# Two-layer adapter network with top-2 routing: one gather for the adapter rows, a bias on a spare row, a reordered middle and tail, and a third product in three rounded passes

### What is the reference?

```python
# layer 0, condition: one shared W, low-rank rows chosen by batch entry
c0 = x @ W.T + b + 2.0 * (x @ lora_As[map0[b]]) @ lora_Bs[map0[b]]
# layer 0, experts: logits = c0 @ Wr.T, softmax over the top 2 of 4
x = x + sum_e gate_e * (c0 @ A_e.T) @ B_e.T * 4.0
# layer 1, condition: a whole 512x512 weight chosen by batch entry
y = x @ weight[map1[b]].T
# layer 1, experts: logits = y @ W_gate.T, top 2 of 8
x = x + y @ W_base.T + b_base + sum_e w_e * (y @ A_e.T) @ B_e.T
```

### What was edited?

1. The eight loads of adapter rows become one indirect load by GpSimd, from row indices computed on VectorE.
2. The bias is no longer spread by `q0_seed`. It is written into a spare row of `own_lora`, against a column of ones in `h0`.
3. There are two warm-up products in place of three, and the head is loaded in three pieces.
4. `y` of entry 1 gets a bank of its own. `q0_lora(1)` moves ahead of the second half of `y_plain(0)`.
5. GpSimd starts `mix1l` only after the products of routing unit 1 (`hw0_ready` 6).
6. Entry 2 of the `y` product goes from `y_plain` to `y_product`, with its splits on ScalarE and VectorE, ahead of `route1(0)` on VectorE.
7. In the tail, `mix_second` of entry 6 goes behind the first part of entry 7; `yT_low(7)` goes ahead of `route1(6)`; the last output is finished and stored in two halves.

```diff
-    WARM = 3
+    WARM = 2
...
-        y_ps = bank[0]
+        y_ps = [bank[2] if b == 1 else bank[0] for b in range(NB)]
...
+            for c, (c0, c1) in enumerate(HEAD):
+                sp.dma_start(head[:, c0:c1], head_dram[:, c0:c1]).then_inc(head_in[c], 16)
...
             load_x(0)
+            sp.wait_ge(slots_in, 16)
+            sp.wait_ge(idx_ready, 1)
             load_x(1)
...
-            pool.wait_ge(slots_in, 16)
-            load_lora(pool, "pool")
...
+            pool.wait_ge(idx_ready, 1)
+            nc.gpsimd.indirect_dma_start(lora[:], None, lora_dram, bass.IndirectOffsetOnAxis(ap=idx[:, 0:1], axis=0)
+                                         ).then_inc(lora_in, 16)
...
+            pool.wait_ge(hw0_ready, 6)
             for c in range(2):
                 pool.wait_ge(mix1_hi, c + 1)
...
             y_copy(1)
+            cond_hi(2, 0)
+            cond_hi(2, 1)
+            x_hi(2)
...
+            dve.wait_ge(sidx_in, 16)
+            nc.vector.scalar_tensor_tensor(idx[:], sidx[:, 0:1], float(R), sidx[:, 1:2], ALU.mult, ALU.add
+                                           ).then_inc(idx_ready, 1)
...
+            for row, (b0, b1) in zip(BROW, UNIT):
+                nc.vector.tensor_copy(own_lora[row:row + 1, b0:b1], biasq_ps[row:row + 1]
+                                      .rearrange("p (a q) -> p a q", a=1).to_broadcast([1, b1 - b0, Q0])
+                                      ).then_inc(own_bias, 1)
...
             x1_pair(1)
+            cond_lo(2, 0)
+            cond_lo(2, 1)
+            x_lo(2)
             route1(0)
...
             finish(NB - 3)
+            yT_low(NB - 1)
             route1(NB - 2)
-            yT_low(NB - 1)
...
-            def q0_seed(u):
-                pe.wait_ge(biasq_ready, 1)
-                j = q0_ps[u].shape[1]
-                mm(q0_ps[u][:, :, R:R + 2 * Q0], ident, biasq[:].rearrange("p (a q) -> p a q", a=1)
-                   .to_broadcast([T, 2 * j, Q0]), start=True, stop=False, skip_group_check=True)
...
-                    if b >= 1:
+                    if b >= 2:
                         pe.wait_ge(y_ready, b)
...
-            q0_batch(7, range(0, 2))
+            q0_batch(7).then_inc(x0_done, 1)
             for c in range(2):
                 delta0_half(0, c)
-            q0_batch(7, range(2, 4)).then_inc(x0_done, 1)
+            h0_transpose(1)
             y_plain(0, 0)
-            h0_transpose(1)
+            q0_lora(1)
             y_plain(0, 1)
-            q0_lora(1)
             y_plain(1, 0)
             y_transpose(0)
             y_plain(1, 1)
...
-                if b == 1:
-                    y_plain(2, 0)
-                else:
-                    y_product(b + 1, 0)
+                y_product(b + 1, 0)
                 hw_transpose(b - 1)
                 y_transpose(b)
...
-            mix_first(NB - 2)
-            y_transpose(NB - 1)
-            mix_second(NB - 2)
+            mix_first(NB - 2, amid=lambda: y_transpose(NB - 1))
...
+            mix_second(NB - 2)
+            hw_transpose(NB - 2)
             mix_second(NB - 1)
...
-            low_rank(NB - 1)
+            low_rank(NB - 1, each=True)
```

More of the change, by code:

```diff
@@ L58, in adaln_ffn_kernel @@
         base0 = head[:, C_BASE:C_BASE + K * D].rearrange("p (k d) -> p k d", k=K)
-        slots = sb("slots", [1, 2 * NB], i32)
+        sidx = sb("sidx", [P, 2], i32)
+        idx = sb("idx", [P, 1], i32)
+        slots = sb("slots", [1, NB], i32)
         lora = sb("lora", [NB * R, 2 * D])
@@ L63, in adaln_ffn_kernel @@
         yTf = warm[:].rearrange("p (k t) -> p k t", k=K)
-        biasx = loraBT
-        biasq = sb("biasq", [T, Q0])
+        BROW = (2 * R, 0)
+        biasx = sb("biasx", [P, K, BROW[0] + 1])
         own_lora = sb("own_lora", [P, NB, Q0])
@@ L129, in adaln_ffn_kernel @@
         outB_ps = [bank[4][:, 0:CB], bank[7][:, 0:CB]]
+        sidx_in = sem("sidx_in")
         slots_in = sem("slots_in")
-        head_in = [sem(f"head_in{c}") for c in range(2)]
+        idx_ready = sem("idx_ready")
+        lora_in = sem("lora_in")
+        HEAD = [(0, C_BASE + D), (C_BASE + D, C_BASE + 3 * D), (C_BASE + 3 * D, C_BASE + 4 * D)]
+        head_in = [sem(f"head_in{c}") for c in range(len(HEAD))]
         x_in = [sem(f"x_in{j}") for j in range(NP)]
@@ L143, in adaln_ffn_kernel @@
         biasq_done = sem("biasq_done")
-        biasq_ready = sem("biasq_ready")
+        own_bias = sem("own_bias")
         loraAT_done = sem("loraAT_done")
@@ L197, in adaln_ffn_kernel @@
         out_ready = sem("out_ready")
+        stored_last = [sem(f"stored_last{c}") for c in range(2)]
         stored = [sem(f"stored{s}") for s in range(2)]
[L200 to L207, removed]
         block = ctx.enter_context(nc.Block())
@@ L225, in load_cond @@
             def load_cond(b):
-                s = sp.value_load(slots[0:1, NB + b:NB + b + 1], min_val=0, max_val=cond1_dram.shape[0] - 1)
-                if b in (3, 4, 5):
+                s = sp.value_load(slots[0:1, b:b + 1], min_val=0, max_val=cond1_dram.shape[0] - 1)
+                if b in (3, 4):
                     sp.wait_ge(y_done, b - 2)
-                elif b >= 6:
-                    sp.wait_ge(cond1_lo, 2 * (b - 5))
+                elif b >= 5:
+                    sp.wait_ge(cond1_lo, 2 * (b - 4))
                 sp.dma_start(cond1f[b % 3][:], cond1_dram[bass.ds(s, 1)].rearrange("s p k n -> p (s k) n")
@@ L238, in _ @@
             load_x(0)
+            sp.wait_ge(slots_in, 16)
+            sp.wait_ge(idx_ready, 1)
             load_x(1)
-            for c in range(2):
-                sp.dma_start(up0f[c * U0:(c + 1) * U0], up0_dram).then_inc(up0_in, 16)
             load_x(2)
             load_x(3)
+            sp.dma_start(up0f[:], up0_dram).then_inc(up0_in, 16)
             load_cond(0)
@@ L249, in _ @@
             sp.dma_start(up1f[:], up1_dram).then_inc(up1_in, 16)
-            sp.wait_ge(pads_set, 3)
+            sp.wait_ge(pads_set, 7)
             for row in (U0, U0 + 32):
@@ L261, in _ @@
             load_cond(7)
+            sp.wait_ge(out_ready, 2 * NB - 1)
+            sp.dma_start(out_dram[NB - 1, :, 0:OA], out_sb[1][:, 0:OA]).then_inc(stored_last[0], 16)
         @block.gpsimd
@@ L265, in _ @@
             TT = nc.gpsimd.tensor_tensor
-            pool.wait_ge(slots_in, 16)
-            load_lora(pool, "pool")
-            nc.gpsimd.memset(h0[0][:], 0.0).then_inc(pads_set, 1)
-            nc.gpsimd.memset(h0[1][:], 0.0).then_inc(pads_set, 1)
+            pool.wait_ge(idx_ready, 1)
+            nc.gpsimd.indirect_dma_start(lora[:], None, lora_dram, bass.IndirectOffsetOnAxis(ap=idx[:, 0:1], axis=0)
+                                         ).then_inc(lora_in, 16)
+            for u in range(2):
+                nc.gpsimd.memset(h0[u][:], 0.0).then_inc(pads_set, 1)
             pool.wait_ge(pads_set, 2)
+            for u in range(2):
+                nc.gpsimd.memset(h0[u][:, BROW[u] // R, 0:1], 1.0).then_inc(pads_set, 1)
+            pool.wait_ge(pads_set, 4)
             nc.gpsimd.memset(biasf[U0:2 * U0], 0.0).then_inc(pads_set, 1)
@@ L274, in _ @@
             nc.gpsimd.memset(hw0Tb[U0:2 * U0].bitcast(fp32), 1.0).then_inc(pads_set, 1)
-            pool.wait_ge(pads_set, 5)
+            pool.wait_ge(pads_set, 7)
             pool.wait_ge(up0_hi, 1)
@@ L313, in h0_copy @@
                 act.wait_ge(x0_done, u + 1)
-                act.wait_ge(pads_set, 2)
+                act.wait_ge(pads_set, 4)
                 for p in range(2):
@@ L329, in _ @@
             left_fold(0)
-            act.wait_ge(up0_in, 32)
-            copy(up0h[:], up0f[:]).then_inc(up0_hi, 1)
             h0_copy(0)
             h0T_copy(0)
+            act.wait_ge(up0_in, 16)
+            copy(up0h[:], up0f[:]).then_inc(up0_hi, 1)
             def cond_hi(b, half):
@@ L338, in cond_hi @@
                     act.wait_ge(cond1_in[b % 3], 16 * (b // 3 + 1))
-                    if b >= 5:
+                    if b >= 4:
                         act.wait_ge(y_done, b - 1)
@@ L425, in _ @@
             y_copy(NB - 1)
+            yT_hi_copy(NB - 1)
             store(NB - 3)
-            yT_hi_copy(NB - 1)
             exp1(NB - 2)
@@ L432, in _ @@
             store(NB - 2)
-            store(NB - 1)
+            act.wait_ge(out_ready, 2 * NB)
+            act.dma_start(out_dram[NB - 1, :, OA:D], out_sb[1][:, OA:D]).then_inc(stored_last[1], 16)
             for p in range(2):
-                act.wait_ge(stored[p], 16 * (NB // 2))
+                act.wait_ge(stored[p], 16 * (NB // 2 - p))
+            for c in range(2):
+                act.wait_ge(stored_last[c], 16)
         @block.vector
@@ L512, in route0 @@
                 for p in range(2):
[L513 to L517, removed]
+                    if nb == 2:
+                        TT(hw0[:, b0 + p].rearrange("p c (e r) -> p c e r", r=R),
+                           q[:, 0, p, E0:Q0].rearrange("p (a e r) -> p a e r", a=1, r=R)
```

(70 more changed lines are left out.)

34 lines of the change are left out of this document (12 added, 22 removed).

### Where does the old version spend its time?

One profiled execution on the slowest core, in us unless ns is written; L12 is line 12 of the kernel. 1 busy time (PEld: TensorE's weight loads), 2 busy tenths in 40 slices (PEclk: granted clock), 3 DMA queues, 4 the chain that ended last, 5 costly groups with the idle time before them and its releaser, 6 DMA issues.

```text
span 104.7 us, 1681 instructions
## 1 busy us (share of the span) xinstructions
PE 96.1 (92%) x564; PEld 79.9 (76%) x564; DVE 62.3 (59%) x195; ACT 34.9 (33%) x70; POOL 13.4 (13%) x18
## 2 busy tenths in 40 slices
PE   3999999999649999996999999999999999999950
PEld 1468999994215659566988998998998998999940
DVE  1100062742395037999799689978968964456860
ACT  0040341012080292672078058148238303221010
POOL 0480035000058036300000000000000000000000
PEclk9999999999995999999999999999999999999995
DMA  2999999999985069004994391020011002020004
GB/s 46 378 247 272 304 386 419 425 407 416 329 346 241 0 206 394 6 3 135 415 383 175 56 391 59 0 82 18 0 52 48 6 19 81 3 100 0 0 27 174
DMA packets 4606, 18.46 MB, mean 176 GB/s; under 512 B 628, under 2 KB 628, under 8 KB 3574
## 3 DMA queue, kind: packets, MB, share of 16 engines
q1 hardware_dynamic: 3284, 15.94, 41.6%
q10 hardware_dynamic: 1250, 2.29, 6.1%
q0 software_dynamic: 64, 0.13, 0.9%
HBM read 16.26 MB, written 2.10 MB: 175 GB/s over the span
## 4 chain that ended last, share of the span: by engine, by line
PE 83%; DVE 8%; issue 4%; ACT 1%; DVEq 0%
PE bank L714 8%; PE bank L778 7%; PE bank L780 7%; PE bank L779 7%; PE bank L664 6%; PE bank L636 5%; PE bank L730 4%; PE bank L725 4%; PE bank L772 3%; PE bank L646 3%; PE bank L785 3%; DVE xT L554 2%; PE bank L760 2%; PE bank L732 2%; PE bank L727 2%
## 5 line engine op out<-in xcount | busy, mean ns | idle before, releaser
L778 PE MATMUL bank<-mix1h,yTh 128*128 128x256 f32 (+1 forms) x52 | 16.2, 311 | 0.0
L780 PE MATMUL bank<-mix1h,yTl 128*128 128x256 f32 (+1 forms) x52 | 16.1, 309 | 0.0
L779 PE MATMUL bank<-mix1l,yTh 128*128 128x256 f32 (+1 forms) x52 | 16.0, 307 | 0.0
L714 PE MATMUL bank<-cond1f,xT 128*128 128x512 f32 x24 | 12.7, 656 | 2.4 <-issue 2.4
L532 DVE TENSOR_TENSOR cond1l<-cond1f,cond1h 128x1024 fp32r<-128x1024 f32 x10 | 12.2, 1222 | 1.1 <-ACT cond1h L342 0.8
L342 ACT CAST cond1h<-cond1f 128x1024 fp32r<-128x1024 f32 x10 | 10.5, 1048 | 0.0
L778 PEld LDWEIGHTS bank<-mix1h,yTh 128*128 128x128 f32 x52 | 9.8, 189 | 0.0
L779 PEld LDWEIGHTS bank<-mix1l,yTh 128*128 128x128 f32 x52 | 9.8, 189 | 0.0
L780 PEld LDWEIGHTS bank<-mix1h,yTl 128*128 128x128 f32 x52 | 9.8, 188 | 0.0
L714 PEld LDWEIGHTS bank<-cond1f,xT 128*128 128x128 f32 x24 | 4.5, 208 | 6.5 <-issue 6.5
L382 ACT ACTIVATE ex<-low 128x8 f32<-128x8 f32 x8 | 1.7, 209 | 23.3 <-DVE low L481 23.3
(11 more groups left out here) (110 smaller groups left out, 187.5 us busy)
## 6 DMA issues: line engine op xcount, KB each, us to landing
cond1f<-cond_dram SPq DMA_DIRECT2D x8, 1024.0 KB, 5.8
xT<-xT_dram SPq DMA_DIRECT2D x4, 512.0 KB, 6.6
xn<-xn_dram SPq DMA_DIRECT2D x4, 512.0 KB, 6.1
out_dram<-out_sb ACTq DMA_DIRECT2D x8, 256.0 KB, 2.0
mix1f<-mix_dram SPq DMA_DIRECT2D x1, 784.0 KB, 12.6
head<-head_dram SPq DMA_DIRECT2D x1, 768.0 KB, 5.8
mix1f<-mix_dram SPq DMA_DIRECT2D x1, 512.0 KB, 13.4
head<-head_dram SPq DMA_DIRECT2D x1, 502.0 KB, 3.8
```

Source lines behind the costliest of these rows:

```text
L714: last = mm(y_ps[:], xT[:, b, k], cond1f[b][:, k], start=k == 0, stop=k == K - 1)
L778: mm(ps, yTh[b % 2][:, k], h[:, k], start=k == 0, stop=False, skip_group_check=True)
L779: mm(ps, yTh[b % 2][:, k], l[:, k], start=False, stop=False, skip_group_check=True)
L780: return mm(ps, yTl[b % 2][:, k], h[:, k], start=False, stop=k == K - 1, skip_group_check=True)
```

### How fast was the old version?

| what | value |
|---|---|
| median of 3 runs | 105.94 us |
| profiled execution, its own time | 106.41 us |
| its span in the profile | 104.7 us |
| TensorE (PE) busy | 96.1 us, 92% |
| VectorE (DVE) busy | 62.3 us, 59% |
| ScalarE (ACT) busy | 34.9 us, 33% |
| GpSimd (POOL) busy | 13.4 us, 13% |
| share of the chain that ended last | PE 83%, DVE 8%, issue 4%, ACT 1% |
| granted TensorE clock, 30 to 35 us | 0.66 of full; 1.00 in every other 5 us stretch to 100 us |
| one `y_plain` matmul record, 128x512 | 656 ns mean, two records for each product of the source |
| one `y_product` matmul, 128x512 | 392 to 415 ns mean, one record each |
| one subtraction for `x1l` on VectorE | 684 ns mean |

### What was predicted before the run?

TensorE, with 83% of the chain, was taken to set the end, through the first low-rank product's start and the tail. 2.9 - 0.4 + 0.7 = 3.2 us off 105.9 us gave 102.7 us, range 100.7 to 104.9 us.

### Did it help?

The edit cost 12.5% of the run time.

The changed kernel took 118.72 us (median of 4 runs, 117.98 to 119.93) against 106.09 us for the kernel before on the same chip. The ratio is 1.125, with a 95% interval from 1.108 to 1.142: clearly slower, where 102.7 us had been forecast. Executions of one kernel fall into faster and slower ones: the ratio is of the faster ones alone (that of the two medians is 1.119), and the profile of the changed kernel is of its slowest run, 119.93 us.

What follows compares the result with a forecast made beforehand.

Steps and rivals of the forecast that it cites:

- The step that failed: At the start, before the first low-rank products: gathered rows landing no earlier than 9.5 to 10 us, so 1.8 of 2.8 us counted.
- The rival: Slow side: gather 4 us late, clock at half for two stretches at the VectorE gaps, about 107 us; chance of slower 0.03.
- it took off 0.4 us: TensorE's three gaps of about 1.5 us each: the clock may fall again as after the 2.43 us wait; 0.4 us off.
- A second step: First stage, from adapter-row transposes to first plain `y` product: no change was named there, counted as 0 us.
- the middle: Entry 1 no longer waits for entry 0's copy: idle 2.43 us gone, half-clock stretch and slow transposes save some 1.7 us.
- The start: Before the adapter rows: one warm-up product (1.8 us) and the seed products (about 1 us) go; 1.8 us counted.
- the third product: Entry 2: three subtractions on VectorE before `route1(0)` cost 3.1 us; about 1 us shorter on TensorE, counted as nothing.
- The tail: End of the kernel: TensorE's work stays the same, halving the last output saves about 0.7 us.

### Why was the prediction wrong?

**The main cause is the gather of the adapter rows, issued beside the loads of `x`, and the TensorE clock that fell while TensorE waited for it.** Put alone into the kernel before, the gather raised the time from 106.24 to 119.24 us. With the eight loads put back, ahead of `x`, the changed kernel fell from 118.72 to 106.70 us. The rows landed 8.6 us after the gather was issued, where each of the eight loads had landed after about 4.9 us. TensorE stopped for 4.54 us, its granted clock fell from 1.00 to 0.50 at 10.3 us, and it stayed there until about 37.6 us (both times worked out from the mean clock of the slice of 1 us, 0.64 and 0.71).

**Where the loss lay: in the clock more than in the lateness.** The rows were used 2.4 us later than before. The stage behind them, most of it products 68 and 84 columns wide, then took 21.9 us in place of 12.0 us. With five extra products that nothing reads in the wait of the kernel that had only the gather, the clock stayed at 1.00 and the time fell from 119.24 to 108.80 us, with the rows no earlier. So filling the wait brought back 10.4 of 13.0 us, and 2.4 us were left. The Trainium skill, page "TensorE: Matmul & The Clock Gate", section "HAM oscillation — how this bites in real kernels", describes a waiting TensorE that returns at half rate. The traces agree, by the 0.50 behind the stop. They show besides that TensorE, busy from 15 to 35 us with mostly narrow products, ran those 20 us at the low clock.

**The step that failed: "the gathered rows may land no earlier than 9.5 to 10 us".** That was taken as a small lateness that cut a gain of 2.8 us down to 1.8 us. They landed at 13.9 us. The forecast took the landing time of the eight loads for the gather, though the diff also put loads of `x` beside it: one is issued ahead of the gather, the others as soon as the indices are ready. With those loads and all behind them held back until the rows were in, the same gather landed in 4.3 us, TensorE did not stop for it, and the time was 106.5 to 106.9 us in half of the runs (110.9 us in the others). The competition was to be seen beforehand: the DMA engines were full, at a share of about 1.0, from 5 to 25 us in the kernel before. The page "DMA: Bandwidth & Descriptors" of the Trainium skill, section "SWDGE vs HWDGE vs iDMA", says that within each DMA engine the queues of GpSimd's and of the other engines' transfers are served in turn. These runs show only the effect, 8.6 to 8.9 us beside the bulk loads against 4.3 us without them. Whether eight loads behind the first load of `x` would have landed as late was not run.

**The rival was named, but priced at a fraction.** The sentence on the slow side had the right event, a gather 4 us late and a fallen clock, and made it 107 us. It put the fallen clock at two later waits for VectorE, for two short stretches, and not at the gather. For a fall of the clock the forecast looked to the one in the trace before, where 512-column products followed the wait and the clock was back within 4 us; it took off 0.4 us. Behind the gather came narrow products, and the half clock lasted for the whole stage.

**A second step failed: the first stage behind the rows was taken as unchanged.** By the profiles, this is where the gain of the change without the gather went. With the eight loads put back, four stretches of the profile (of a run of 110.22 us) can be set against the kernel before. From the transposes of the adapter rows to the first plain `y` product it took 16.4 us in place of 12.0 us. From there to the end of entry 1's product it took 8.1 us in place of 12.5 us. From there to the first low-rank product it took 16.0 us in place of 12.2 us, and from there to the end 56.4 us in both. The forecast had 0, -4.1, +3.5 and -0.7 us for these. So the 4.4 us won in the middle went in the first stage. The start brought nothing in this run either: its 24 fold products took 5.32 us in place of 3.18 us, and the transposes began at 11.75 us, against 11.57 us before, where 1.8 us less had been forecast. There the copy `up0h` on ScalarE had moved behind other copies, GpSimd's two operations of 1.26 us fell beside the routing, and two VectorE operations took 1.05 and 1.30 us in place of 0.18 us each. TensorE waited 1.55 us for that routing, and its clock then read 0.50 from 25 to 28 us. The changed kernel with five extra products in its wait for the rows (profiled at 117.2 us) shows the same slow operations and the same wait. No run moved the copy back, so this cause is read from two profiles and not shown by an experiment. The runs of 106.6 to 106.7 us with the eight loads were not profiled; in two of the three the mean clock was 1.00, so there the loss can't be the same in every part.

**The middle and the third product: nearly as forecast.** A bank of its own for entry 1 did what was forecast: in the changed kernel too the stretch took 8.9 us in place of 12.5 us, with the 2.43 us idle and the slow records gone. The gate product of routing unit 1 took 0.18 us in place of 1.57 us, once GpSimd stood still. Then VectorE had the splits of entry 2. They were priced at 3.1 us, with 0.4 us for the clock and nothing from the shorter product. They took 53.80 - 49.78 = 4.0 us, since the subtraction for `x1l` took 1.75 us in place of 0.68 us while GpSimd ran an operation of 1.43 us. TensorE waited 2.22 and 0.81 us, and its clock fell to 0.50 from 54 to 61 us. With the third product plain again and all else changed, the kernel took 114.73 us in place of 118.72 us: the three passes cost 4.0 us, where 3.5 us had been counted. The kernel with both taken back was not run; 106.6 - 4.0 = 102.6 us is only an estimate for it, if the two add up.

**The tail: no gain.** 0.7 us was forecast. From the first mix product of entry 6 to the end it took 117.8 - 103.63 = 14.2 us, against 104.7 - 90.57 = 14.1 us before. The lower part of the low-rank input of entry 6 now comes later (110.24 us), and VectorE does it ahead of the routing of entry 7. That routing then ended at 112.83 us, and TensorE waited 0.34 us for it before its last transpose at 112.88 us. From that transpose to the end it took 4.9 us, against 5.2 us before. No run tested the tail alone.

### What carries over to other kernels?

When several small loads become one gather, ask which bulk loads will be in flight beside it: the landing time that is read from the small loads does not carry over, and holding the bulk loads back halved it here. A wait of TensorE can cost far more than its length: this one, of 4.1 us in the kernel with the gather alone, came with a loss of 13 us, so look at what follows a wait before pricing it. Before moving work to VectorE to shorten a product on TensorE, find the engine that the stage waits for: here a product that was to be 1 us shorter on TensorE cost 4 us of VectorE, right in the stage where TensorE was already waiting for it. And when a copy is moved, ask whose work it releases, and beside what that work will then run.

### What did the runs show of the hardware that was not expected?

- After the stop, the granted clock was 0.50 for 27 us (10.3 to 37.6 us), though TensorE was busy without a break from 15 us on, mostly with products 68 to 84 columns wide. It came back at 37.6 us, 1.7 us after the first 512-column product. With the gather alone it came back at 35.2 us, during 84-column products that followed eight 256-column ones, and with the third product plain at 35.8 us, right after the first 512-column product.
- The clock did not fall at one fixed time after TensorE stopped. In the changed kernel it fell 0.9 us after the start of the stop (9.4 to 10.3 us). With the gather alone it fell 4.5 us after (10.25 to 14.8 us), when TensorE was already busy again.
- A wait of the same length did not always end alike. The 2.43 us for entry 0's copy was followed by 3.11 us for four records in the kernel before and 3.58 us with the gather alone, but by 1.96 us, with the clock at 1.00, in the two runs where the wait for the rows had been filled or `x` held back.
- Products on zeros, read by nothing, held the granted clock through a wait, and 10.4 us came back.
- Small VectorE operations ended with the GpSimd operation that they ran beside: 1.05 us to 20.52 us beside one that ended at 20.48 us, and 1.30 us to 21.75 us beside one that ended at 21.69 us, in place of 0.18 us each.
- The times of the kernels with two warm-up products and eight loads, and with x held back, lie at two levels some 3.5 to 4 us apart. In the run of 110.2 us with eight loads that was profiled, the granted clock read 1.00, yet 24 fold products took 5.32 us in place of 3.18 us. The reading of 1.00 at the start does not show the pace: the first 128x512 float32 records took 0.95 us each (3.78 us for four), and the same shape took 0.43 us each at 34.5 us (1.72 us for four), both at a reading of 1.00. What decides between the levels stays open.
